# Loading two thirds of expert 0's weights one stage earlier, and keeping TensorE's unit counts in registers

### What does this kernel compute?

```python
shared = einsum(silu(x @ sh_gate_w.T) * (x @ sh_up_w.T), sh_down_w)
probs = softmax(x @ router_weight.T); top_v, top_i = top_k(probs, 2)
combine = (one_hot(top_i, 8) * (top_v / top_v.sum())[..., None]).sum(axis=1)
for e in range(8):
    gate, up = split(x @ gate_up_proj[e].T)
    out = out + (silu(gate) * up @ down_proj[e].T) * combine[:, e:e + 1]
out = out + sigmoid(x @ shared_gate_w.T) * shared
```

### What was edited?

While the shared expert's stage is still in its first unit, SyncE loads pieces 0 and 1 of expert 0 into `stage`, the buffer through which the shared expert's weights came, as soon as the last of those has been split. The buffer outlives the stage, and ScalarE and VectorE split the two pieces out of it at the start of the next; only piece 2 of expert 0 is still loaded there, with pieces 0 and 1 of expert 1 issued right behind it. TensorE reads all eight counts and eight first units into registers at the head of the shared expert's stage, ahead of its first transpose there, and its loop over the experts is written out eight times. The other engines still read their two numbers at each expert.

```diff
--- before.py
+++ after.py
@@ -1620,13 +1620,22 @@
 def moe(nc, c, tag, x_in, x_out, w, sorted_x, sorted_y, shared_sum, mx_weights, mx_quantised, route):
     place, weight, shared_gate, table = route.place, route.weight, route.shared_gate, route.table
     x_rows = x_in.rearrange("(n p) d -> n p d", p=P)
+
+    WN = EC * (KC * 2 * P + D)
+    PIECES = 3
+    piece = [slice(n * WN // PIECES, (n + 1) * WN // PIECES) for n in range(PIECES)]
+    EARLY = 2
+    assert KC * 2 * P + D == WN // PIECES
+    count, first_unit = [], []
+    kept = ExitStack()
+    stage = Room(nc, kept, tag + "k").sb("stage", [P, EARLY, KC * 2 * P + D], F32)
     with ExitStack() as ctx:
         room = Room(nc, ctx, tag + "s")
         sb, sem = room.sb, room.sem
         m = Mlp(nc, room, c, SC)
         wu = (sb("wu_hi", [P, SC, KC, 2 * P], F32R), sb("wu_lo", [P, SC, KC, 2 * P], F32R))
         wd = (sb("wd_hi", [P, SC, D], F32R), sb("wd_lo", [P, SC, D], F32R))
-        stage = sb("stage", [P, 2, KC * 2 * P + D], F32)
+        early_in = sem("early_in")
         o_sb = sb("o_sb", [P, UT, D], F32)
         xr_sb = sb("xr_sb", [P, UT, D], F32)
         xr_in = sem("xr_in")
@@ -1667,6 +1676,10 @@
                             quant.transfers(sp, s, j, more=True)
                             j += 1
                 load(s + 1)
+                if with_weights:
+                    sp.wait_ge(w_lo, SC + 2)
+                    for n in range(EARLY):
+                        sp.dma_start(stage[:, n, :], w["experts"][0][:, piece[n]]).then_inc(early_in, 16)
                 for j in range(j, quant.PER):
                     quant.transfers(sp, s, j, more=True)
                 sp.wait_ge(gated_out, s * UT + UT)
@@ -1687,6 +1700,7 @@
             sp.wait_ge(gated_out, NU * UT)
             sp.dma_start(yu[NU - 1], o_sb[:, :, :]).then_inc(stored, 16)
             sp.wait_ge(stored, NU * 16 + 16)
+            sp.wait_ge(early_in, EARLY * 16)
 
         @block.gpsimd
         def _(pool):
@@ -1721,6 +1735,10 @@
 
         @block.tensor
         def _(pe):
+
+            for e in range(E):
+                count.append(pe.value_load(table[0:1, e:e + 1], min_val=1, max_val=TOKENS // ROWS))
+                first_unit.append(pe.value_load(table[0:1, e + E:e + E + 1], min_val=0, max_val=UNITS - 1))
             m.turn(pe, 0)
             with pe.Fori(0, NU) as s:
                 for f in range(SC):
@@ -1814,15 +1832,12 @@
         room = Room(nc, ctx, tag + "e")
         sb, sem = room.sb, room.sem
         m = Mlp(nc, room, c, EC)
-        WN = EC * (KC * 2 * P + D)
         UPN = EC * KC * 2 * P
         wraw = sb("wraw", [P, WN], F32)
         whl = [(sb(f"w{u}_hi", [P, WN], F32R), sb(f"w{u}_lo", [P, WN], F32R)) for u in range(2)]
         wu = [tuple(x[:, 0:UPN].rearrange("p (f k n) -> p f k n", f=EC, k=KC) for x in whl[u]) for u in range(2)]
         wd = [tuple(x[:, UPN:].rearrange("p (f n) -> p f n", f=EC) for x in whl[u]) for u in range(2)]
         o_sb = sb("o_sb", [P, UT, D], F32)
-        PIECES = 3
-        piece = [slice(n * WN // PIECES, (n + 1) * WN // PIECES) for n in range(PIECES)]
         w_in = [sem(f"w_in{n}") for n in range(PIECES)]
         w_hi, w_split = sem("w_hi"), sem("w_split")
         w_used = sem("w_used")
@@ -1832,20 +1847,15 @@
         xu = sorted_x.rearrange("(s t p) d -> s p t d", p=P, t=UT)
         yu = sorted_y.rearrange("(s t p) d -> s p t d", p=P, t=UT)
 
-        def for_units(eng, begin_expert, unit, end_expert=None):
+        def for_units(eng, unit):
 
             with eng.Fori(0, E // 2) as i:
                 for u in range(2):
                     e = i * 2 + u
-                    begin_expert(e, u)
                     n = eng.value_load(table[0:1, bass.ds(e, 1)], min_val=1, max_val=TOKENS // ROWS)
                     s0 = eng.value_load(table[0:1, bass.ds(e + E, 1)], min_val=0, max_val=UNITS - 1)
                     with eng.Fori(0, n) as j:
                         unit(eng.snap(s0 + j, min_val=0, max_val=UNITS - 1), u)
-                    if end_expert:
-                        end_expert(s0 + n)
-
-        nothing = lambda e, u: None
 
         @block.sync
         def _(sp):
@@ -1860,7 +1870,7 @@
                 load(s + 1)
                 sp.wait_ge(copied, s + 1)
                 sp.dma_start(yu[bass.ds(s, 1)].rearrange("o p t d -> (o p) t d"), o_sb[:, :, :]).then_inc(stored, 16)
-            for_units(sp, nothing, unit)
+            for_units(sp, unit)
             n = sp.value_load(table[0:1, E - 1:E], min_val=1, max_val=TOKENS // ROWS)
             s0 = sp.value_load(table[0:1, 2 * E - 1:2 * E], min_val=0, max_val=UNITS - 1)
             sp.wait_ge(stored, (s0 + n) * 16 + 16)
@@ -1877,7 +1887,7 @@
 
             def split(e, u, last=False):
                 for n in range(PIECES):
-                    pool.wait_ge(w_in[n], e * 16 + 16)
+                    pool.wait_ge(w_in[n], e * 16 + (0 if n < EARLY else 16))
                     if n == 0:
                         pool.wait_ge(w_used, e + 1)
                     pool.sem_inc(apart, 1)
@@ -1889,10 +1899,11 @@
                         pool.wait_ge(w_split, e * PIECES + n + 1)
                         load(e + 1, n)
 
-            for n in range(PIECES):
+            for n in range(EARLY, PIECES):
                 load(0, n)
-
-            for n in range(PIECES):
+            for n in range(EARLY):
+                load(1, n)
+            for n in range(EARLY, PIECES):
                 pool.wait_ge(w_split, n + 1)
                 load(1, n)
             split(1, 1)
@@ -1913,17 +1924,21 @@
                 for f in range(EC):
                     m.down(pe, s, f, wd[u])
 
-            def end_expert(units):
-                pe.wait_ge(m.h_used, units * EC + 3)
+            for e in range(E):
+                n, s0 = count[e], first_unit[e]
+                pe.wait_ge(w_split, e * PIECES + PIECES)
+                with pe.Fori(0, n) as j:
+                    unit(pe.snap(s0 + j, min_val=0, max_val=UNITS - 1), e % 2)
+                pe.wait_ge(m.h_used, (s0 + n) * EC + 3)
                 pe.sem_inc(w_used, 1)
-
-            for_units(pe, lambda e, u: pe.wait_ge(w_split, e * PIECES + PIECES), unit, end_expert)
 
         @block.scalar
         def _(act):
             for n in range(PIECES):
-                act.wait_ge(w_in[n], 16)
-                nc.scalar.activation(whl[0][0][:, piece[n]], wraw[:, piece[n]], ACT.Copy).then_inc(w_hi, 1)
+                if n >= EARLY:
+                    act.wait_ge(w_in[n], 16)
+                first = stage[:, n, :] if n < EARLY else wraw[:, piece[n]]
+                nc.scalar.activation(whl[0][0][:, piece[n]], first, ACT.Copy).then_inc(w_hi, 1)
                 if n == 0:
                     m.split_x_hi(act, 0)
 
@@ -1935,7 +1950,7 @@
                 m.split_h_hi(act, s, 1)
                 m.split_h_hi(act, s, 2)
                 m.split_x_hi(act, s + 1)
-            for_units(act, nothing, unit)
+            for_units(act, unit)
 
         @block.vector
         def _(dve):
@@ -1946,7 +1961,8 @@
             dve.sem_inc(m.o_used, 1)
             for n in range(PIECES):
                 dve.wait_ge(w_hi, n + 1)
-                nc.vector.tensor_tensor(whl[0][1][:, piece[n]], wraw[:, piece[n]],
+                first = stage[:, n, :] if n < EARLY else wraw[:, piece[n]]
+                nc.vector.tensor_tensor(whl[0][1][:, piece[n]], first,
                                         whl[0][0][:, piece[n]].bitcast(F32), ALU.subtract).then_inc(w_split, 1)
                 if n == 0:
                     m.split_x_lo(dve, 0)
@@ -1964,8 +1980,10 @@
                 nc.vector.tensor_copy(o_sb[:, :, :], m.o_ps[:, :, :]).then_inc(copied, 1)
                 dve.wait_ge(copied, s + 1)
                 dve.sem_inc(m.o_used, 1)
-            for_units(dve, nothing, unit)
-
+            for_units(dve, unit)
+
+
+    kept.close()
 
     with ExitStack() as ctx:
         room = Room(nc, ctx, tag + "g")
```

### What did one profiled run look like?

How to read it: one execution, slowest core, us unless ns; L and a number is a source line. 1 busy time by engine, 2 the same in 40 slices (tenths; PEclk the granted TensorE clock), 3 DMA queues, 4 the chain that set the end, 5 groups by cost and what they waited for, 6 DMA issues and landing times. The chain is left out here.

```text
span 2496.8 us, 45712 instructions
## 1 busy us (share of the span) xinstructions
PE 2036.4 (82%) x14866; PEld 1651.0 (66%) x14867; DVE 1611.5 (65%) x3404; ACT 829.7 (33%) x2423; POOL 1193.7 (48%) x1556
## 2 busy tenths in 40 slices
PE   6999957776799999779898338988669999757776
PEld 5887747776698999778888225666458878433332
DVE  4666647996877667544343547677446677548887
ACT  3444522210411111122121135565435555433332
POOL 2444437985455555434342426655325555313332
PEclk9999978995999999989999668889679999879998
DMA  4232335652633333344341550110041110041111
GB/s 152 77 118 84 119 115 145 131 110 78 216 116 122 103 99 105 112 151 145 109 139 67 202 179 18 43 50 26 34 135 46 49 59 26 27 134 46 38 50 42
DMA packets 116958, 238.37 MB, mean 95 GB/s; under 512 B 12576, under 2 KB 33696, under 8 KB 114816
## 3 DMA queue, kind: packets, MB, share of 16 engines
q1 hardware_dynamic: 97792, 180.56, 21.7%
q0 software_dynamic: 9856, 39.85, 4.9%
q10 hardware_dynamic: 9216, 16.78, 3.2%
HBM read 160.97 MB, written 76.19 MB: 95 GB/s over the span
## 5 line engine op out<-in xcount | busy, mean ns | idle before, releaser
L92 PE MATMUL moes_gu_ps<-moes_xT_hi,moes_wu_hi 128*128 128x256 f32 x704 | 201.4, 286 | 7.3 <-DVE moes_wd_lo L1771 7.3
L93 PE MATMUL moes_gu_ps<-moes_xT_lo,moes_wu_hi 128*128 128x256 f32 x704 | 201.2, 286 | 0.0
L94 PE MATMUL moes_gu_ps<-moes_xT_hi,moes_wu_lo 128*128 128x256 f32 x704 | 200.9, 285 | 0.0
L448 POOL TENSOR_SCALAR cross_p_sb<-cross_p_sb,cross_rsum 128x256 f32<-128x256 f32 x256 | 117.7, 479 | 111.1 <-DVE cross_rsum L861 111.1
L92 PE MATMUL moee_gu_ps<-moee_xT_hi,moee_w_hi 128*128 128x256 f32 x504 | 146.5, 291 | 28.1 <-issue 28.1
L448 POOL TENSOR_SCALAR mha_p_sb<-mha_p_sb,mha_rsum 128x128 f32<-128x128 f32 (+1 forms) x256 | 103.8, 425 | 130.7 <-DVE mha_rsum L861 130.7
L720 ACT ACTIVATE cross_p_sb<-cross_s_ps,cross_nmax 128x256 f32<-128x256 f32 x256 | 118.4, 488 | 126.4 <-DVE cross_nmax L855 126.4
L2260 POOL TENSOR_TENSOR mxf_fine<-mxf_inner,mxf_inverse 128x512 f32<-128x512 f32 x64 | 67.0, 1047 | 174.3 <-DVE mxf_inverse L2421 174.3
L720 ACT ACTIVATE mha_p_sb<-mha_s_ps,mha_nmax 128x128 f32<-128x128 f32 (+1 forms) x256 | 104.7, 435 | 127.5 <-DVE mha_nmax L852 127.1
L2304 PE MATMUL mxf_gu_ps<-mx_wT,mxf_xqT 128*128 128x512 bf16 x512 | 125.1, 390 | 26.2 <-DVE mxf_inner L2479 25.0
L93 PE MATMUL moee_gu_ps<-moee_xT_lo,moee_w_hi 128*128 128x256 f32 x504 | 145.4, 289 | 0.0
(11 more groups left out here) (477 smaller groups left out, 6954.7 us busy)
## 6 DMA issues: line engine op xcount, KB each, us to landing
moee_wraw<-in_moe_experts POOLq DMA_DIRECT2D x24, 768.0 KB, 5.2
sorted_x<-mha_zeros SPq DMA_DIRECT2D x16, 1024.0 KB, 7.8
moes_mx_w<-in_mx_weights SPq DMA_DIRECT2D x48, 256.0 KB, 2.8
moee_x_sb<-sorted_x SPq DMA_DIRECT2D x22, 512.0 KB, 3.9
sorted_y<-moee_o_sb SPq DMA_DIRECT2D x21, 512.0 KB, 3.0
moes_stage<-in_moe_shared SPq DMA_DIRECT2D x11, 768.0 KB, 4.3
convb_strip_hi<-strips ACTq DMA_DIRECT2D x32, 256.0 KB, 3.5
convb_strip_lo<-strips ACTq DMA_DIRECT2D x32, 256.0 KB, 4.1
```

The lines of the kernel that those rows point to most:

```text
L92: nc.tensor.matmul(out, lhs[0], rhs[0], start=first, stop=False)
L93: nc.tensor.matmul(out, lhs[0], rhs[1], start=False, stop=False)
L94: return nc.tensor.matmul(out, lhs[1], rhs[0], start=False, stop=last)
L448: last = nc.gpsimd.tensor_scalar(x, x, rsum[:, g % 2, h, tt:tt + 1], out_scale, ALU.mult, ALU.mult)
```

### What were the times without the change?

| what | us |
|---|---|
| median of 3 runs (lowest to highest) | 2494.29 (2492.85 to 2496.09) |
| the profiled execution, its own time | 2498.45 |
| the profiled execution, span of the trace | 2496.8 |
| TensorE busy in the span | 2036.4 (82%) |
| TensorE busy from 1072 to 1388 (routed experts, 316.0 us) | 292.5 |
| TensorE idle before the routed experts' gate and up matmuls (L92), put down to "issue": 8 times, the longest 12.1 | 28.1 |
| ScalarE: cast of one weight piece of expert 0 (L1926); high part of the transposed input (L1497) | 1.48; 1.00 |

### What happened to the run time?

The changed kernel took 2475.86 us (median of 8 runs, 2466.31 to 2483.64); beside it the kernel before took 2500.59 us (8 runs, 2492.85 to 2508.30). That is about twice the 12 us that the sum gave, and the time is just outside the stated range (2476 to 2489). That it is outside by 0.1 us only is luck: the forecast was counted down from 2494.29 us, the median of three runs, and beside the changed kernel the kernel before took 6.3 us more than that.

The account below looks back on a forecast made before the run. TensorE, busy 292.5 of 316 us in the routed experts' stage, was taken to set the time there. Savings of 11 + 5.6 - 4.4 = 12 us gave 2482 us, range 2476 to 2489.

Parts of the forecast that it names:

- the sum: Whole kernel: 11 us at the expert boundaries plus 5.6 at the routed stage's start minus 4.4 at the shared stage's head, 12 us saved.
- the seven pauses: TensorE's idle time before each expert after the first: 2.3 us each, 0.4 to 0.8 to remain, about 11 us saved.
- The start of the routed stage: Routed experts' stage, before its first matmul: TensorE starts at about 1065.7 instead of 1071.3, 5.6 us saved.
- The head of the shared stage: Before the shared stage's first transpose: sixteen reads at 0.6 us make the transposes 5.3 us late, about 4.4 us lost.
- The rival: Head reads 0.9 us each, code-fetch stalls at each expert, late input: head loses 9 us, boundaries nothing, about 2498; slower 0.02.
- The early load: Shared expert's stage: the load goes out when the weight transfers are over and should cost nothing.

### Why the gain was twice what was forecast

**The main cause.** TensorE no longer reads its two numbers at each of the seven later experts, in a rolled loop. That takes 19.9 us out of the 20 routed units (of 256 rows each) behind the first: 304.5 us before, 284.6 after, in one trace each. With the register half of the change alone they took 284.7 us and the kernel 18.8 us less than before (ratio 0.9925, 0.9904 to 0.9947). Of the 1.8 us that each pause lost, 1.3 are the reads and 0.5 the rolled loop with its computed addresses: with the reads put back at the experts and the loop left written out, the pauses were 1.80 us. With the early load alone the units stayed at 304.4 us and the kernel took 4.8 us less (0.9981, 0.9958 to 1.0003). The two halves make 23.6 us together, the whole change 25.8 (21 to 31).

**The step that failed.** The forecast had the place and the direction right, but it gave the seven pauses 11 us (1.6 each), and the units behind them gave back 19.9. This is the term that was mis-sized: it priced a pause at its own length less a remainder, and put the clock and the other waits at nothing. It holds 8.7 us of the 13.8 by which the saving passed the forecast; how the rest falls is told at the end of this section.

**What the term lacked.** Its three parts, from the rows of before and after:

- The pauses themselves went from 16.0 to 3.3 us for seven experts, 12.7 us saved where 11.2 (1.6 x 7) were forecast. I had left 0.4 to 0.8 us of each, for fear that the next input would now land too late; 0.48 was left, and the changed kernel's trace has no wait for an input there. That is 1.5 us of the miss.
- 4.1 us are TensorE's clock, which the forecast left out. It treated a pause as costing its own length. But the rows of the kernel before show 3 us at a granted clock of 0.50 to 0.67 right behind some of its waits: an expert's first unit with a pause of 2.08 us took 17.44 us from transpose to transpose, one with a pause of 2.10 us and full clock 16.01. Of the 32 waits of 1.76 to 2.54 us in these units, over the six traces, nine had such a stretch at them, and no stretch stood anywhere else. The three traces with 9 or 10 such waits lost clock two or three times, the three with a single one once between them. TensorE's busy time for the same matmuls followed: 281.0 us with three stretches (twice), 280.4 with two, 278.8 with one, 276.9 with none (twice). Putting the reads back at the experts in the changed kernel brought pauses of 1.8 us and two of the stretches back. The Trainium skill, "TensorE: Matmul & The Clock Gate", section "What's actually happening", says that "the default state is throttled, and activity releases the throttle"; the traces agree in that each stretch stands behind idle time and ends while the engine works. Which of the pauses is hit, these runs do not settle.
- 3.1 us, the rest, are side waits that shrank with the pauses: TensorE's waits for the low part of the hidden layer (5.9 to 4.4 us) and for an input (1.4 us to none). An input wait of 1.5 us did occur in the variant with its reads behind the first transpose. They were not tested by themselves.

**The start of the routed stage was right in size and in mechanism.** With two of expert 0's three weight pieces already there, the forecast let one chain set the start: the input's transposes, its split, the cast of the second piece, two subtractions, 5.6 us less in all. Measured: 5.85 us less from first transpose to first matmul (14.04 to 8.19 us). The chain ran as argued: the transposes ended at 1067.02 us, and behind them came, in the changed kernel,

```profile
1067.05 1.02 ACT L1497 ACTIVATE moee_xT_hi<-moee_t_ps 128x1024 fp32r<-128x1024 f32 x1 [4.06 <-PE moee_t_ps L1465]
1067.97 1.48 ACT L1941 ACTIVATE moee_w_hi<-moek_stage 128x1536 fp32r<-128x1536 f32 x1
...
1069.48 1.76 DVE L1965 TENSOR_TENSOR moee_w_lo<-moek_stage,moee_w_hi 128x1536 fp32r<-128x1536 f32 x1
1071.15 1.75 DVE L1965 TENSOR_TENSOR moee_w_lo<-moee_wraw,moee_w_hi 128x1536 fp32r<-128x1536 f32 x1
```

and the first matmul at 1073.24. The saving splits as argued: with the early load alone 4.1 us, with the registers alone 1.5.

**The head of the shared stage costs a little more than I said.** Forecast: sixteen reads at 0.6 us ahead of the first transpose, 4.4 us lost. They took 0.68 us each (621.2 to 632.0 us), and TensorE's idle time up to its first gate matmul grew by 5.9 us (14.0 to 19.9). With the reads put behind the first transpose it was 18.0.

**The rival did not happen.** I had named stalls on fetching the code of the expert loop, written out eight times, as the way to a slower kernel. The written-out loop left 0.48 us between experts, and even with the reads in it, it paused 0.5 us less than the rolled one.

**The early load was put at no cost, and that is neither shown nor refuted.** The shared stage's own matmuls, beside which it runs, took 410.0 us from first to last before and 411.8 in the changed kernel. The four traces with the early load have 409.2 to 413.4 us, the two without it 410.0 and 410.3.

**What adds up and what stays open.** Row by row: -19.9 (20 units), -0.7 (the unit before them), -5.85 (start), +5.9 (head), +1.8 (the shared stage's matmuls) make -18.8 us; the spans differ by 23.9. Of the rest, 3.1 us stand in the attention stage behind the mixture, which the change doesn't touch (from its first transposes to those of the next stage), and 1.8 us between the last routed unit and that stage. The shared stage's matmuls and then the attention stage, before and after each:

```profile
632.82:1042.80 409.98, 388.66 (x2677) 361.98 (x2678) 307.32 (x598) 85.03 (x201) 229.00 (x219) 0.98 0.38 119
638.78:1050.60 411.82, 392.03 (x2678) 365.63 (x2679) 307.58 (x598) 84.05 (x199) 229.30 (x218) 0.97 0.39 122
...
1464.70:1813.10 348.40, 279.67 (x2048) 196.78 (x2048) 221.28 (x547) 173.34 (x628) 180.28 (x368) 0.84 0.14 47
1444.20:1789.50 345.30, 275.39 (x2048) 194.63 (x2048) 221.65 (x547) 173.19 (x628) 180.99 (x368) 0.86 0.14 47
```

Both differences are TensorE's clock again: 3.4 us more and 4.3 us less busy for the same matmuls. Over the six traces the attention stage, with its code unchanged, took from 338.0 us at a granted clock of 0.90 to 348.4 at 0.84, so single traces differ there by more than the 3.1 us. The interval of the saving, 21 to 31 us, leaves at least 2 us and in the middle 7 that no row of the mixture accounts for. Whether the change itself moves the clock of later stages, these runs do not show.

### What carries over to other kernels?

A number that TensorE read into a register at a loop boundary stopped it here for the whole read; read such numbers ahead, in a stretch where the engine waits anyway, and look for a stretch long enough, since here the reads took 10.8 us and delayed the first matmul by 5.9. Where the engine is TensorE and pauses are about 2 us, as here, price a pause above its length: look at the granted clock behind each in the profile, since shortening the pauses also gave back 4.1 us of clock here. And when a releaser is named in front of a late instruction, check when it ended: the queue itself may have been busy with register work.

### What did the runs show of the hardware?

- A table read with a constant place took TensorE's queue 0.68 us in a row of sixteen, though the load itself is only 0.30 of it (the rest are register operations, the check and the gaps between them). Two reads with a computed place, in a rolled loop, and the loop itself made a pause of 2.29 us, two with a constant place in a loop written out 1.80, none 0.48.
- VectorE's subtractions of the hidden layer take 0.42 us in the median, but one took 3.29 us and two together 4.95 while GpSimd subtracted a weight piece, and the 1.93 us wait of TensorE that remains in the changed kernel stood behind the latter. Its timeline:

```profile
1307.41 3.50 POOL L1896 TENSOR_TENSOR moee_w_lo<-moee_wraw,moee_w_hi 128x1536 fp32r<-128x1536 f32 x1
1307.89 3.29 DVE L1523 TENSOR_TENSOR moee_h_lo<-moee_h_sb,moee_h_hi 128x256 fp32r<-128x256 f32 x1
...
1311.44 4.95 DVE L1523 TENSOR_TENSOR moee_h_lo<-moee_h_sb,moee_h_hi 128x256 fp32r<-128x256 f32 x2
1312.59 3.51 POOL L1896 TENSOR_TENSOR moee_w_lo<-moee_wraw,moee_w_hi 128x1536 fp32r<-128x1536 f32 x1
...
1316.44 0.50 PE L92 MATMUL moee_o_ps<-moee_w_hi,moee_h_hi 128*128 128x512 f32 x1 [1.93 <-DVE moee_h_lo L1523]
```

The ends of the two engines' instructions fall together (1310.91 and 1311.18 us; 1316.10 and 1316.39). The Trainium skill, "SBUF — State Buffer", section "Terms", says that VectorE and GpSimd share a port pair that one of them holds for its whole instruction while the other is blocked; these rows agree.
